# Layer 2's cross attention: unrolled sweeps, three buffers, remainders on VectorE, sums taken by the exponential

**Profiler page.** The page is one execution under the profiler, slowest core; times in us unless marked ns, Lnnn a source line. Parts: engine busy times, 40 slices in busy tenths (PEclk is TensorE's granted clock), DMA queues, the critical chain, the costliest instruction groups (busy, mean ns, idle before and its releaser), DMA issues. The chain is left out here.

```text
span 3171.6 us, 76646 instructions
## 1 busy us (share of the span) xinstructions
PE 2683.0 (85%) x32393; PEld 2114.9 (67%) x32394; DVE 2200.4 (69%) x3880; ACT 1917.2 (60%) x2968; POOL 1218.9 (38%) x1347
## 2 busy tenths in 40 slices
PE   6999999965899999983676734999999999999995
PEld 5777777744677777762335733788888888888874
DVE  6888788744777778762426755677777777777772
ACT  3777777741577777772105702677777777777762
POOL 2777777730577777770114302111111111111110
PEclk7999999985899999996788755999999999999997
DMA  2000000010000000005586411000000000000002
GB/s 114 25 13 25 25 25 13 13 50 23 24 14 25 25 25 19 19 2 214 204 353 191 134 73 35 2 13 14 14 13 14 13 14 13 13 14 13 2 2 87
DMA packets 33101, 152.72 MB, mean 48 GB/s; under 512 B 3328, under 2 KB 3584, under 8 KB 27392
## 3 DMA queue, kind: packets, MB, share of 16 engines
q1 hardware_dynamic: 30720, 141.63, 12.2%
q0 software_dynamic: 2048, 6.29, 0.5%
HBM read 147.78 MB, written 0.13 MB: 47 GB/s over the span
## 5 line engine op out<-in xcount | busy, mean ns | idle before, releaser
L1136 DVE TENSOR_TENSOR l3x_plo<-l3x_p,l3x_phi 128x512 f16<-128x512 f32 x392 | 290.2, 740 | 120.5 <-ACT l3x_phi L997 115.4
L889 POOL TENSOR_TENSOR l3x_negated<-l3x_shift,l3x_maxima 128x4 f32<-128x4 f32 x56 | 32.9, 587 | 698.9 <-DVE l3x_maxima L1122 698.9
L996 ACT ACTIVATE l3x_p<-psum,l3x_unscale 128x512 f32<-128x512 f32 x392 | 269.3, 687 | 41.3 <-PE psum L1291 38.2
L410 ACT ACTIVATE l0x_p<-psum 128x1024 f32<-128x1024 f32 x196 | 201.3, 1027 | 132.1 <-PE psum L668 99.1
L410 ACT ACTIVATE l1x_p<-psum 128x1024 f32<-128x1024 f32 x196 | 201.3, 1027 | 131.3 <-PE psum L668 98.4
L314 POOL TENSOR_TENSOR l0x_plo<-l0x_p,l0x_phi 128x1024 f16<-128x1024 f32 x98 | 222.1, 2267 | 147.3 <-ACT l0x_phi L411 147.2
L314 POOL TENSOR_TENSOR l1x_plo<-l1x_p,l1x_phi 128x1024 f16<-128x1024 f32 x98 | 221.9, 2264 | 147.1 <-ACT l1x_phi L411 147.0
L997 ACT ACTIVATE l3x_phi<-psum,l3x_unscale 128x512 f16<-128x512 f32 x392 | 267.3, 682 | 0.0
L506 DVE TENSOR_REDUCE l0x_maxima<-psum 128x1 f32<-128x448 f32 x448 | 248.5, 617 | 13.8 <-DVE l0x_vrest L495 7.3
L506 DVE TENSOR_REDUCE l1x_maxima<-psum 128x1 f32<-128x448 f32 x448 | 248.3, 617 | 12.6 <-DVE l1x_vrest L495 0.9
L1118 DVE TENSOR_REDUCE l3x_maxima<-psum 128x1 f32<-128x448 f32 x448 | 256.5, 614 | 0.0
(11 more groups left out here) (828 smaller groups left out, 9696.9 us busy)
## 6 DMA issues: line engine op xcount, KB each, us to landing
experts_up<-w_up SPq DMA_DIRECT2D x32, 1024.0 KB, 18.3
experts_down<-w_down SPq DMA_DIRECT2D x32, 512.0 KB, 22.3
l0x_ctx<-ctxT SPq DMA_DIRECT2D x14, 896.0 KB, 4.6
l1x_ctx<-ctxT SPq DMA_DIRECT2D x14, 896.0 KB, 4.6
l2x_ctx<-ctxT SPq DMA_DIRECT2D x28, 448.0 KB, 4.1
l2x_ctx<-ctx SPq DMA_DIRECT2D x28, 448.0 KB, 3.9
l3x_ctx<-ctxT SPq DMA_DIRECT2D x14, 896.0 KB, 4.5
l3f_w<-mlps SPq DMA_DIRECT2D x3, 2180.0 KB, 8.5
```

The lines of the kernel that those rows point to most:

```text
L410: nc.scalar.activation(p32[:, u], src, ACT.Exp)
L996: nc.scalar.activation(shape(p32[:, at % 2]), src, ACT.Exp, scale=unscale[:, g:g + 1])
L1136: nc.vector.tensor_tensor(plo[:, at % 2], p32[:, at % 2], phi[:, at % 2], ALU.subtract).then_inc(plo_ready, 1)
```

**Starting point.**

| | before |
|---|---|
| median of 3 runs | 3167.58 us (3166.86 to 3167.65) |
| the profiled execution | 3173.51 us |
| its span | 3171.6 us |
| first sweep, about | 1680 to 1742 us |
| turn from one sweep to the other, about | 1742 to 1751 us |
| second sweep, about | 1751 to 1825 us |

**Reference program.**

```python
x = x + xattn(layernorm(x), ctx)

def xattn(image_emb, text_emb, Wq, bq, Wk, bk, Wv, bv):
    scale = D ** (-0.5)
    q = einsum('bsd,ed->bse', image_emb, Wq) + bq
    k = einsum('bsd,ed->bse', text_emb, Wk) + bk
    v = einsum('bsd,ed->bse', text_emb, Wv) + bv
    probs = softmax(einsum('bqd,bkd->bqk', q, k) * scale, axis=-1)
    return einsum('bqk,bkd->bqd', probs, v)
```

**Modification.** Both sweeps are written out, without loops. Pieces have three buffers instead of two, and the splitting runs two pieces ahead in the first sweep. The lower part of both halves of a piece is computed on VectorE, and GpSimd does nothing here. In the second sweep a piece is 896 consecutive keys, with seven of them on each partition, so that the exponential reads and writes consecutive elements; a transpose takes every seventh key as its weights. The exponential adds up its own outputs (accum_out) into a column for each piece, and VectorE adds the 14 columns once at the end; likewise each piece's maximum has a column of its own. The sum of the products starts with the first matmul instead of with a product of zeros.

```diff
-    PAIRS = NCH // 2
-    RING = 2
+    NB = 3
...
-        ctxb = s.sb("ctx", [P, 2, 2, CH])
-        chi, clo = s.sb("chi", [P, 2, DT * CH], F32R), s.sb("clo", [P, 2, DT * CH], F32R)
+        ctxb = s.sb("ctx", [P, NB, 2, CH])
+        chi, clo = s.sb("chi", [P, NB, DT * CH], F32R), s.sb("clo", [P, NB, DT * CH], F32R)
         scores = s.sb("scores", [P, KEYS])
         p32 = s.sb("p32", [P, 2, CH])
         pThi, pTlo = s.sb("pThi", [P, 2, CH], F32R), s.sb("pTlo", [P, 2, CH], F32R)
         qT, qk = s.sb("qT", [P, DT, P]), s.sb("qk", [P, DT, P])
         qh, ql = s.sb("qh", [P, DT, P], F32R), s.sb("ql", [P, DT, P], F32R)
         qb = s.sb("qb", [P, 1])
-        part, run = s.sb("part", [P, 2, 1]), s.sb("run", [P, 2])
-        neg, rden = s.sb("neg", [P, 1]), s.sb("rden", [P, 1])
-        zeros = s.sb("zeros", [3, D], BF16)
+        tops, totals = s.sb("tops", [P, NCH]), s.sb("totals", [P, NCH])
+        top, neg, rden = s.sb("top", [P, 1]), s.sb("neg", [P, 1]), s.sb("rden", [P, 1])
...
-        ctxN = core.dram["ctx"].rearrange("(p t) d -> p (t d)", p=P)
-        by_tile = scores[:].rearrange("q (p t) -> q t p", p=P)
-        def pT_psum(b):
-            return ps[:, 2 * b:2 * b + 2, :].rearrange("p a n -> p (a n)")[:, 0:CH]
+        ctxN = core.dram["ctx"].rearrange("(c p t) d -> c p (t d)", p=P, t=TPC)
+        def pT_psum(c):
+            return ps[:, 2 * (c % 2):2 * (c % 2) + 2, :].rearrange("p a n -> p (a n)")[:, 0:CH]
+        def keys(c):
+            return scores[:, c * CH:(c + 1) * CH]
         block = s.ctx.enter_context(nc.Block())
         @block.sync
         def _(sp):
...
-        @block.gpsimd
-        def _(pool):
-            pool.sem_inc(lo_ready, RING)
-            pool.sem_inc(lo2_ready, RING)
-            pool.sem_inc(used, RING)
-            pool.sem_inc(kept, RING)
-            pool.sem_inc(pTlo_ready, RING)
-            with pool.Fori(0, NCH) as i:
-                for b in range(2):
-                    pool.wait_ge(hi_ready, i * 4 + (2 * b + 1))
-                    nc.gpsimd.tensor_tensor(clo[:, b, 0:CH], ctxb[:, b, 0], chi[:, b, 0:CH].bitcast(F32),
-                                            ALU.subtract).then_inc(lo_ready, 1)
+            for n in range(2 * NCH):
+                for k in range(2):
+                    c = n % NCH
+                    src = ctxT[:, k, c * CH:(c + 1) * CH] if n < NCH else ctxN[c, :, k * CH:(k + 1) * CH]
+                    if n >= NB:
+                        sp.wait_ge(lo_ready, 2 * (n - NB) + k + 1)
+                    sp.dma_start(ctxb[:, n % NB, k], src).then_inc(ctx_in[2 * (n % NB) + k], 16)
         @block.scalar
         def _(act):
             norm.scalar(act)
-            def upper(i, load):
-                b = load % 2
-                act.wait_ge(used, i * 2 + (load + 1))
+            def upper(n):
+                if n >= NB:
+                    act.wait_ge(used, n - NB + 1)
                 for k in range(2):
-                    act.wait_ge(ctx_in[2 * b + k], i * 16 + (load // 2 + 1) * 16)
-                    nc.scalar.activation(chi[:, b, k * CH:(k + 1) * CH], ctxb[:, b, k], ACT.Copy).then_inc(
+                    act.wait_ge(ctx_in[2 * (n % NB) + k], 16 * (n // NB + 1))
+                    nc.scalar.activation(chi[:, n % NB, k * CH:(k + 1) * CH], ctxb[:, n % NB, k], ACT.Copy).then_inc(
                         hi_ready, 1)
-            def exps(i, n0):
-                b = n0 % 2
-                if n0 > 1:
-                    act.wait_ge(part_ready, i * 2 + (NCH + n0 - 1))
-                nc.scalar.activation(p32[:, b].rearrange("q (t p) -> q t p", t=TPC),
-                                     by_tile[:, bass.ds(i * (2 * TPC) + n0 * TPC, TPC), :], ACT.Exp,
-                                     bias=neg[:]).then_inc(exp_ready, 1)
-            def body_b(i, b, more):
-                if more:
-                    exps(i, b + 1)
-                act.wait_ge(pT_in_psum, i * 2 + (b + 1))
-                nc.scalar.activation(pThi[:, b], pT_psum(b), ACT.Copy).then_inc(pThi_ready, 1)
-                if more:
-                    upper(i, NCH + b + 1)
-            upper(0, 0)
+            def exps(c):
+                if c >= 2:
+                    act.wait_ge(pT_in_psum, c - 1)
+                nc.scalar.activation(p32[:, c % 2], keys(c), ACT.Exp, bias=neg[:],
+                                     accum_out=totals[:, c:c + 1]).then_inc(exp_ready, 1)
+            upper(0)
+            upper(1)
             act.wait_ge(qk_ready, 1)
...
+            for c in range(NCH):
+                upper(c + 2)
+                act.wait_ge(used, c + 1)
+                nc.scalar.activation(keys(c).rearrange("p (a n) -> p a n", a=2),
+                                     ps[:, 2 * (c % 2):2 * (c % 2) + 2, 0:BLK], ACT.Identity,
+                                     bias=qb[:]).then_inc(kept, 1)
             act.wait_ge(neg_ready, 1)
...
+            exps(0)
+            for c in range(NCH):
+                if c + 1 < NCH:
+                    exps(c + 1)
+                act.wait_ge(pT_in_psum, c + 1)
+                if c >= 2:
+                    act.wait_ge(used, NCH + c - 1)
+                nc.scalar.activation(pThi[:, c % 2], pT_psum(c), ACT.Copy).then_inc(pThi_ready, 1)
+                if c + 2 < NCH:
+                    upper(NCH + c + 2)
         @block.vector
         def _(dve):
             chain = Chain(dve, chain_sem)
             norm.vector(dve, chain)
-            nc.vector.memset(zeros[:], 0.0)
-            nc.vector.memset(run[:, 1:2], 0.0)
-            chain(nc.vector.memset(run[:, 0:1], -3.0e38))
             dve.wait_ge(q_in_psum, 1)
             for k in range(DT):
                 last = nc.vector.tensor_scalar(qT[:, k, :], ps[:, 4, k * P:(k + 1) * P],
                                                core.weight("xbq")[:, k:k + 1], D ** -0.5, ALU.add, ALU.mult)
             last.then_inc(qT_ready, 1)
+            def lower(n):
+                for k in range(2):
+                    cols = slice(k * CH, (k + 1) * CH)
+                    dve.wait_ge(hi_ready, 2 * n + k + 1)
+                    nc.vector.tensor_tensor(clo[:, n % NB, cols], ctxb[:, n % NB, k], chi[:, n % NB, cols].bitcast(F32),
+                                            ALU.subtract).then_inc(lo_ready, 1)
+            lower(0)
             dve.wait_ge(qk_in_psum, 1)
             nc.vector.tensor_copy(qb[:], ps[:, 5, D:D + 1])
             qk_flat, qh_flat, ql_flat = (t[:].rearrange("p k t -> p (k t)") for t in (qk, qh, ql))
             chain(nc.vector.tensor_copy(qk_flat, ps[:, 5, 0:D]))
             split(nc, qh_flat, ql_flat, qk_flat, chain).then_inc(qk_ready, 1)
-            def joined(i, count, col, b, op):
-                dve.wait_ge(part_ready, i * 2 + (count + 1))
-                if b:
-                    dve.wait_ge(step, i * 2 + count)
-                nc.vector.tensor_tensor(run[:, col:col + 1], run[:, col:col + 1], part[:, b], op).then_inc(step, 1)
-                if b:
-                    dve.wait_ge(step, i * 2 + (count + 1))
-            def lower(i, load):
-                b = load % 2
-                dve.wait_ge(hi_ready, i * 4 + 2 * (load + 1))
-                nc.vector.tensor_tensor(clo[:, b, CH:2 * CH], ctxb[:, b, 1], chi[:, b, CH:2 * CH].bitcast(F32),
-                                        ALU.subtract).then_inc(lo2_ready, 1)
-            lower(0, 0)
...
-            nc.vector.tensor_scalar(neg[:], run[:, 0:1], -1.0, None, ALU.mult).then_inc(neg_ready, 1)
-            def summed(i, n0):
-                dve.wait_ge(exp_ready, i * 2 + (n0 + 1))
-                nc.vector.tensor_reduce(part[:, n0 % 2], p32[:, n0 % 2], AX.X, ALU.add).then_inc(part_ready, 1)
-                joined(i, NCH + n0, 1, n0 % 2, ALU.add)
-            def body_b(i, b, more):
-                if more:
-                    summed(i, b + 1)
-                dve.wait_ge(pThi_ready, i * 2 + (b + 1))
-                nc.vector.tensor_tensor(pTlo[:, b], pT_psum(b), pThi[:, b].bitcast(F32),
+            lower(1)
+            for c in range(NCH):
+                lower(c + 2)
+                dve.wait_ge(kept, c + 1)
+                nc.vector.tensor_reduce(tops[:, c:c + 1], keys(c), AX.X, ALU.max).then_inc(tops_ready, 1)
+            dve.wait_ge(tops_ready, NCH)
+            chain(nc.vector.tensor_reduce(top[:], tops[:], AX.X, ALU.max))
+            nc.vector.tensor_scalar(neg[:], top[:], -1.0, None, ALU.mult).then_inc(neg_ready, 1)
+            for c in range(NCH):
+                dve.wait_ge(pThi_ready, c + 1)
+                nc.vector.tensor_tensor(pTlo[:, c % 2], pT_psum(c), pThi[:, c % 2].bitcast(F32),
                                         ALU.subtract).then_inc(pTlo_ready, 1)
-                if more:
-                    lower(i, NCH + b + 1)
...
-            chain(nc.vector.reciprocal(rden[:], run[:, 1:2]))
-            dve.wait_ge(used, 2 * NCH + RING)
+                if c + 2 < NCH:
+                    lower(NCH + c + 2)
```

(106 more changed lines are left out.)

**Predicted.** No engine was full; the chain split, remainder, products, read-out through two buffers bounded both sweeps, stretched by TensorE's slow clock. Gains of 11, 14 and 2 us made 27, giving 3140 us, between 3127 and 3154, with 0.91 for faster.

**Outcome.** Faster: a run takes 1.0% less time than it did.

The median went from 3167.6 to 3135.9 us, 31.8 us less: a ratio of 0.9897, with a 95% interval of 0.988 to 0.9914. Single executions lie between 3132.0 and 3139.1 us after and between 3166.9 and 3171.1 before; the profiled ones took 3135.0 and 3173.5 us.

What follows compares the result with a forecast made beforehand.

Steps and rivals of the forecast that it cites:

- a chain through two buffers set a piece's time: Both sweeps before: split on ScalarE, remainder, products, read-out set the pace; exponentials 4.4 us apart at full clock, 6.2 where it fell.
- 3.5 us a piece from VectorE's 3.24 and some gaps: First sweep: VectorE's two remainders and maximum need 3.24 us; with small gaps 3.5 against 4.3, 11 us less.
- 4.3 us a piece instead of 5.3: Second sweep: ScalarE needs 3.8 us, TensorE 3.5 at full clock, 5.9 at the slow one; 4.3 taken, 14 us less.
- a clock that stays up: Second sweep: TensorE's clock assumed up most of the time, for 4.3 us a piece; mean granted clock before 0.79.
- the exponential over consecutive scores would cost what the read-out of as many scores does: Second sweep, ScalarE: exponential falls from 2.02 us over strided reads to about the contiguous read-out's 1.01.
- The strided weight loads, named as the way to slower: Second sweep's transposes: slow loads delay products; 3 us more a piece means 28 us loss, about 3183 us; slower 0.04.
- Start and turn: Layer 2's cross attention, outside the two sweeps' per-piece gains: 2 us less together.

**Why the prediction was right, and where its terms were off.**

It forecast 3140 us, 27 us less; the median is 3135.9, 31.8 less. In the step itself, layer 2's cross attention, more was saved: 34.6 us against a second trace of the kernel before, 41.6 against the first. (The kernel before was profiled twice.) So the forecast was 7.6 to 14.6 us short in the step, and that the whole came nearer is in part luck. What it said of the mechanism, that a chain through two buffers set a piece's time before the change, the runs bear out: in the first sweep ScalarE waited 25.3 us for products before and 5.2 after. The step's length in us, from the first transpose of its layer norm to that of the next step's, over all kernels that were profiled (the first sweep goes from the first score product to the first exponential, the second from there to the last product):

| kernel | step | first sweep | second sweep | its clock |
|---|---|---|---|---|
| before, first trace | 162.0 | 64.1 | 79.7 | 0.77 |
| before, second trace | 155.0 | 64.6 | 72.1 | 0.91 |
| before, loops written out | 148.0 | 60.5 | 69.4 | 0.93 |
| after, two buffers and GpSimd's half | 138.3 | 60.8 | 61.4 | 0.92 |
| after, exponential over strided reads | 127.7 | 46.0 | 65.2 | 0.96 |
| after, two buffers | 126.7 | 51.7 | 58.7 | 0.91 |
| after, GpSimd's half | 122.4 | 45.9 | 60.0 | 0.93 |
| after | 120.4 | 46.1 | 57.9 | 0.92 |

**The main cause of the outcome** lies in the first sweep: the third buffer and the remainders on VectorE alone took the waiting for a piece's two remainders out of the chain split, remainder, products, read-out. With both remedies taken back, that is two buffers and GpSimd's half of the remainder, the step took 138.3 us against 120.4, 17.9 more, 14.7 of them in the first sweep, which then took as long (60.8 us) as in the kernel before with nothing but its loops written out (60.5). The two remedies overlap. The third buffer, with splitting two pieces ahead, is enough by itself: with GpSimd's half in place the first sweep was 45.9 us, as short as after (46.1). VectorE alone, with two buffers, brought it to 51.7. With GpSimd, the two remainders take turns, 2.1 + 0.95 us a piece, and with two buffers ScalarE waits at the end of that chain (20.5 us in all, against 5.2 after). How much of the 14.7 us is the clock, 0.89 on average there against 0.94, was not separated.

The second cause is the exponential over consecutive scores: with the strided read alone put back, the second sweep took 7.3 us more. Loops written out, alone in the kernel before, went with 3.6 to 4.1 us less in the first sweep, by one trace; the whole time did not fall (3164.5 us beside 3164.8). In both traces of before VectorE's remainder waited in that sweep for the instruction that joins a piece's maximum to the running one, 2.5 us in six waits, and not once with the loops out; where the rest came from was not tried, nor the sum by the exponential alone.

**The first sweep was mis-sized.** The prediction took 3.5 us a piece from VectorE's 3.24 and some gaps, and a gain of 11 us; it was 18.0 to 18.5. VectorE does set this sweep, 44.33 us busy of 46.1, but at 3.00 us a piece: records of back-to-back instructions overlap by 0.08 us, three make 0.24, and there were next to no gaps to add. The piece's maxima began 4.33 us apart before (1686.4 to 1742.7 in 13 steps) and 2.99 after (1690.1 to 1729.0), and 14 x 1.34 is 18.8 us: the half microsecond a piece is the whole error.

**The second sweep came out near its size, by luck.** Forecast were 4.3 us a piece instead of 5.3, 14 us less. The sweep is 14.2 us shorter than in the second trace of before, but both paces were taken too long: the exponentials follow each other after 3.84 us now, and they did after 4.75 in that trace, where the prediction's trace had 5.27. Against the prediction's trace the sweep is 21.8 us shorter; the 7.6 between go with that execution's low clock (0.77 against 0.91), as ScalarE's and VectorE's busy times were the same to 0.2 us. The forecast of a clock that stays up held: 0.92, with one slow spell at the turn between the sweeps.

**That the exponential over consecutive scores would cost what the read-out of as many scores does was right**: 1.03 us beside 1.01. Over scores 392 bytes apart, in a kernel alike but for the order of the keys, it took 2.05 us. The Trainium skill's page Advanced Engine Details and Errata, section SBUF Cachelines, states that SBUF has lines of 16 bytes, that at least two hits on a line are needed to hide the access latency, and that a different line at each access costs a penalty; the trace agrees.

**The strided weight loads, named as the way to slower, cost next to nothing.** A weight load's record grew from 142 to 216 ns when its columns lie 28 bytes apart, but seven transposes went only from about 0.98 to 1.03 us. The prediction put 3 us a piece on this way to a slower kernel; it was 0.05. The loads of before and of after:

```profile
L2026 PEld LDWEIGHTS psum<-consts,l2x_p x98: 137/142/231, 1746.4 to 1815.6; 128*128 128x128 f32 x98
L1970 PEld LDWEIGHTS psum<-consts,l2x_p x98: 198/216/230, 1731.7 to 1782.6; 128*128 128x128 f32 x98
```

**Start and turn** were put at 2 us together, with no row behind it; from the first transpose to the first score product 9.7 us became 8.1, 1.6 less, and the turn from the last score product to the first product of the second sweep stayed at 10.1 to 10.2 us.

**Why the whole shows less than the step**: the profiled execution of after began the step 5.7 us later than the first trace of before and 1.7 later than the second, by layers 0 and 1, which are the same code. The step's start varied by 5.9 us over eight traces with no relation to the kernel. Executions without a trace cannot be divided so.

**What to carry to other kernels.**

When two fixes each shorten or hide the same chain, taking back one shows little: here, in the first sweep, 5.6 us and nothing alone, 14.7 together; so take back the pair before calling either of them idle. For an engine that is full, read its pitch from starts in the timeline, since adding up records overstates it. And before a difference in the clock is put down to a change, take a second trace of the kernel before: one sweep of the same kernel took 79.7 and 72.1 us.

**What the runs showed of the hardware that was not expected.**

GpSimd's subtraction keeps VectorE out even for a one-column instruction. This is from the first sweep of before:

```profile
1704.58 2.10 POOL L1860 TENSOR_TENSOR l2x_clo<-l2x_ctx,l2x_chi 128x896 fp32r<-128x896 f32 x1 [3.65 <-ACT l2x_chi L1873]
...
1704.92 1.77 DVE L1932 TENSOR_TENSOR l2x_run<-l2x_run,l2x_part 128x1 f32<-128x1 f32 x1
```

Joining the maximum (two inputs of 128x1 in SBUF) takes 0.16 us when GpSimd is idle; here it begins 0.34 us after GpSimd's subtraction and ends with it, after 1.77 us. The maximum over 896 scores, with one input, took 1.07 to 1.09 us throughout, beside GpSimd too. The page SBUF — State Buffer of the Trainium skill, section Who interferes with whom, states that a VectorE instruction with two inputs in SBUF contends with a GpSimd instruction that reads SBUF, and that one with at most one, outside VectorE's two-port modes, does not; the trace agrees.

The sum that the exponential takes along costs ScalarE 0.09 us, not its record of 0.19: after, the split of the turned exponentials begins at 1750.70, 0.09 us after the read of the sum at 1750.61.
